# Dense expert units moved around the block lists, placement from the last token tile, two banks for the gate-up product

## The edit

The first 16 dense units stand ahead of the ranks, 10 between the ranks and the two products that spread the list of blocks, and 6 between those and placement; none stand within placement. All 32 rotate through banks 0 to 3. Placement goes from token tile 15 down to tile 0; as tile 15 has the most rows (`highs(t)` grows with t), its products start the accumulation, and VectorE's clearing of the banks is gone. ScalarE reads all dense units ahead of its first `tok1h`. In the block pipeline the gate-up product alternates between banks 2 and 5, and waits for the product of the block before the last instead of the last one.

```diff
@@ -515,22 +515,17 @@
                 return eng.value_load(lists[0:1, b.num:b.num + 1], min_val=0, max_val=E - 1)
             return (b.word >> (EBITS * b.in_word)) & (E - 1)
 
-        PX, PDH, PGU, PDY, PH = 0, 1, 2, 3, 4
+        PX, PDH, PGU, PDY, PH = 0, 1, (2, 5), 3, 4
         MIN_STEPS = NT + 1
-        DUNITS, DEARLY = NT * ND // 2, 10 * ND // 2
+        DUNITS = NT * ND // 2
+        BEFORE_RANKS, BEFORE_ROWS = 8 * ND // 2, 13 * ND // 2
 
         class DenseUnit:
 
             def __init__(self, k):
                 self.k, self.t, self.pair, self.ring = k, k // (ND // 2), k % (ND // 2), k % 2
-                self.bank = k % 4 if k < DEARLY else (4, 7)[k % 2]
+                self.bank = k % 4
                 self.h = dense_h[:, k * 2 * INTER:(k + 1) * 2 * INTER].rearrange("p (e n) -> p e n", e=2)
-
-        def dense_late(t):
-
-            per = ND // 2
-            k = DEARLY + (t - 1) // 2 * per
-            return [DenseUnit(n) for n in range(k, k + per)] if t > 0 and t % 2 == 1 and k < DUNITS else []
 
         def pipeline(eng, steps, stages, words=False, beside_tiles={}, written_out=False):
 
@@ -566,6 +561,10 @@
 
             return P * (t + 1) // LOW
 
+        def placed_tiles():
+
+            return [(n, NT - 1 - n) for n in range(NT)]
+
         def experts_tensor(eng, F):
             L = F.ln
             for i in range(NT // U):
@@ -584,7 +583,7 @@
 
             def dense_gate_up(d):
                 if d.k >= 4:
-                    eng.wait_ge(F.dense_act, d.k - 3 if d.k < DEARLY else d.k - 1)
+                    eng.wait_ge(F.dense_act, d.k - 3)
                 for k in range(KC):
                     ins = eng.matmul(ps[:, d.bank, 0:2 * GU], xnT[:, k, d.t * P:(d.t + 1) * P],
                                      wgu_sb[:, k, d.pair * 2 * GU:(d.pair + 1) * 2 * GU], start=k == 0, stop=k == KC - 1)
@@ -592,7 +591,7 @@
 
             eng.wait_ge(L.xt, NT)
             eng.wait_ge(s_wgu, 16 * (F.n + 1))
-            for k in range(DEARLY):
+            for k in range(BEFORE_RANKS):
                 dense_gate_up(DenseUnit(k))
 
             eng.wait_ge(F.told, F.ACT)
@@ -606,28 +605,30 @@
             for t in range(NT):
                 ins = eng.matmul(ps[:, 6, 0:ES], ones_bf[:, :], act_bf[:, t, :], start=t == 0, stop=t == NT - 1)
             ins.then_inc(F.made, 1)
+            for k in range(BEFORE_RANKS, BEFORE_ROWS):
+                dense_gate_up(DenseUnit(k))
 
             eng.wait_ge(F.told, F.ROWS)
             for q in range(2):
                 eng.matmul(ps[:, 7, q * P:(q + 1) * P], ones_r[:, :], v_diag[:, q, :], start=True, stop=True)
                 ins = eng.matmul(ps[0:1, 6, q * P:(q + 1) * P], lists_f[:, q:q + 1], ident[:, :], start=True, stop=True)
             ins.then_inc(F.made, 1)
-
-            for t in range(NT):
-                eng.wait_ge(F.low1h, t + 1)
-                eng.wait_ge(F.tok1h, t + 1)
+            for k in range(BEFORE_ROWS, DUNITS):
+                dense_gate_up(DenseUnit(k))
+
+            eng.wait_ge(F.dense_act, DUNITS)
+            for n, t in placed_tiles():
+                eng.wait_ge(F.low1h, n + 1)
+                eng.wait_ge(F.tok1h, n + 1)
                 h = highs(t)
                 for q in range(PARTS):
 
                     ins = eng.matmul(ps_flat[0:4 * h, q * 4 * LOW:(q + 1) * 4 * LOW],
-                                     tok1h[:, t % 2, q, 0:h, :].rearrange("p y e -> p (y e)"),
-                                     low1h[:, t % 2, q, :, :].rearrange("p x e -> p (x e)"),
-                                     start=False, stop=False, skip_group_check=True)
+                                     tok1h[:, n % 2, q, 0:h, :].rearrange("p y e -> p (y e)"),
+                                     low1h[:, n % 2, q, :, :].rearrange("p x e -> p (x e)"),
+                                     start=n == 0 and q % 2 == 0, stop=n == NT - 1, skip_group_check=True)
                 ins.then_inc(F.used1h, 1)
-                for d in dense_late(t):
-                    dense_gate_up(d)
-
-            eng.wait_ge(F.dense_act, DUNITS)
+
             eng.wait_ge(F.told, F.PICK)
             eng.wait_ge(F.entries, 1)
             for half in range(2):
@@ -665,10 +666,10 @@
             def gate_up(b):
                 e = expert_of(eng, b)
                 eng.wait_ge(F.xgT, b.num + 1)
-                if not (isinstance(b.num, int) and b.num < 1):
-                    eng.wait_ge(F.h, b.num)
+                if not (isinstance(b.num, int) and b.num < 2):
+                    eng.wait_ge(F.h, b.num - 1)
                 for k in range(KC):
-                    ins = eng.matmul(ps[:, PGU, 0:GU], xgT[:, b.u % 2, k * P:(k + 1) * P],
+                    ins = eng.matmul(ps[:, PGU[b.u % 2], 0:GU], xgT[:, b.u % 2, k * P:(k + 1) * P],
                                      wgu_sb[:, k, ds(e * GU, GU)], start=k == 0, stop=k == KC - 1)
                 ins.then_inc(F.gu, 1)
 
@@ -707,17 +708,15 @@
                 eng.activation(dense_g[:, d.ring, :, :], gu[:, :, 0, :], ACT.Silu)
                 eng.activation(dense_u[:, d.ring, :, :], gu[:, :, 1, :], ACT.Copy).then_inc(F.dense_act, 1)
 
-            for k in range(DEARLY):
+            for k in range(DUNITS):
                 dense_out(DenseUnit(k))
-            for t in range(NT):
-                eng.wait_ge(F.high1h, t + 1)
-                wait_past(eng, F.used1h, t - 1)
+            for n, t in placed_tiles():
+                eng.wait_ge(F.high1h, n + 1)
+                wait_past(eng, F.used1h, n - 1)
                 h = highs(t)
-                eng.activation(tok1h[:, t % 2, :, 0:h, :], high1h[:, t % 2, :, 0:h, :], ACT.Copy,
+                eng.activation(tok1h[:, n % 2, :, 0:h, :], high1h[:, n % 2, :, 0:h, :], ACT.Copy,
                                scale=cc("tok1")[:, t:t + 1])\
                    .then_inc(F.tok1h, 1)
-                for d in dense_late(t - 1):
-                    dense_out(d)
             steps = loaded(eng, F)
             if F.n == 0:
                 eng.wait_ge(F.made, F.PICKED)
@@ -734,7 +733,7 @@
                 eng.wait_ge(F.gu, b.num + 1)
                 if not (isinstance(b.num, int) and b.num < 2):
                     eng.wait_ge(F.h, b.num - 1)
-                eng.activation(sg[:, b.u % 2, :], ps[:, PGU, 0:INTER], ACT.Silu).then_inc(F.silu, 1)
+                eng.activation(sg[:, b.u % 2, :], ps[:, PGU[b.u % 2], 0:INTER], ACT.Silu).then_inc(F.silu, 1)
 
             def copy_h(b):
                 eng.wait_ge(F.h_t, b.num + 1)
@@ -815,9 +814,6 @@
             reduce(col["sum"], all_(val), ALU.add)
             inverse(col["sum"][:, :], col["rsum"][:, :])
             eng.tensor_tensor(all_(cw), all_(val), token_cols(col["rsum"]), ALU.mult).then_inc(F.told, 1)
-
-            eng.wait_ge(F.dense_act, DEARLY)
-            did(eng.memset(ps[:, 0:4, :], 0.0))
 
             eng.wait_ge(F.made, F.RANKS)
             did(eng.tensor_copy(rank_i[:, :], ps[:, 5, 0:NT * ES]))
@@ -873,13 +869,13 @@
                 return a[:, t, :].rearrange("p (q e) -> p q e", e=4).unsqueeze(2).broadcast_to([P, PARTS, n, 4])
             def every_part(lo, n):
                 return numbers[:, lo:lo + n, :].unsqueeze(1).broadcast_to([P, PARTS, n, 4])
-            for t in range(NT):
+            for n, t in placed_tiles():
                 h = highs(t)
-                wait_past(eng, F.tok1h, t - 1)
-                eng.tensor_tensor(high1h[:, t % 2, :, 0:h, :], by_four(high_f, t, h), every_part(1, h), ALU.is_equal)\
+                wait_past(eng, F.tok1h, n - 1)
+                eng.tensor_tensor(high1h[:, n % 2, :, 0:h, :], by_four(high_f, t, h), every_part(1, h), ALU.is_equal)\
                    .then_inc(F.high1h, 1)
-                wait_past(eng, F.used1h, t - 1)
-                eng.tensor_tensor(low1h[:, t % 2, :, :, :], by_four(low_f, t, LOW), every_part(0, LOW), ALU.is_equal)\
+                wait_past(eng, F.used1h, n - 1)
+                eng.tensor_tensor(low1h[:, n % 2, :, :, :], by_four(low_f, t, LOW), every_part(0, LOW), ALU.is_equal)\
                    .then_inc(F.low1h, 1)
 
             eng.wait_ge(F.used1h, NT)
@@ -927,7 +923,7 @@
                 if not (isinstance(b.num, int) and b.num < 2):
                     eng.wait_ge(F.h_t, b.num - 1)
                 eng.scalar_tensor_tensor(out=hh[:, b.u % 2, :], in0=sg[:, b.u % 2, :], scalar=xg[:, b.u, ds(e + D, 1)],
-                                         in1=ps[:, PGU, INTER:GU], op0=ALU.mult, op1=ALU.mult).then_inc(F.h, 1)
+                                         in1=ps[:, PGU[b.u % 2], INTER:GU], op0=ALU.mult, op1=ALU.mult).then_inc(F.h, 1)
 
             def copy_y(b):
                 if not (isinstance(b.num, int) and b.num < RING):
```

## The program it belongs to

```python
x = x + attn_a(layernorm(x)); x = x + ffn(layernorm(x))
x = x + attn_b(layernorm(x)); x = x + ffn(layernorm(x))

def ffn(x, gate_weight, gate_up_proj, down_proj, alpha):   # 2048 tokens, 32 experts, hidden 256, inter 96
    probs = softmax(x @ gate_weight.T)
    topv, topi = top_k(probs, 8)                            # normalised, those under 0.05 dropped,
    ...                                                     # weights normalised again -> combine[token, expert]
    for each expert e:
        g, u = split(x @ w_gu[e].T)
        out += (silu(g) * u) @ w_d[e].T * combine[:, e]
```

## The kernel as it stood

| | |
|---|---|
| time before, median of 3 runs | 1253.26 us (1252.25 to 1256.29) |
| time of the profiled execution | 1253.05 us |
| its span | 1251.3 us |
| mean granted TensorE clock over the span | 0.878 |
| PE busy | 935.1 us (75%) |
| POOL busy | 727.9 us (58%) |
| DVE busy | 665.8 us (53%) |
| ACT busy | 493.7 us (39%) |
| second mixture-of-experts layer: gate-up weights landed | 891.6 us |
| its placement on TensorE, first to last product | 935.9 to 977.3 us |
| its first gather begins, last scatter-add of the chain lands | 986.1 us, 1228.2 us |

### Its profile

The page is one execution under the profiler, slowest core; times in us unless marked ns, Lnnn a source line. Parts: engine busy times, 40 slices in busy tenths (PEclk is TensorE's granted clock), DMA queues, the critical chain, the costliest instruction groups (busy, mean ns, idle before and its releaser), DMA issues.

```text
span 1251.3 us, 24119 instructions
## 1 busy us (share of the span) xinstructions
PE 935.1 (75%) x6492; PEld 731.3 (58%) x6493; DVE 665.8 (53%) x2496; ACT 493.7 (39%) x1221; POOL 727.9 (58%) x796
## 2 busy tenths in 40 slices
PE   5879566777868606999999999987559477887860
PEld 4676345656656405777777777767335365665640
DVE  4356673323333237888888888874646432333232
ACT  2224233232323224667676676762224132322220
POOL 1013154888888774666666666662122578888874
PEclk9978797898898858999999999995679699889885
DMA  9940002555555560000000000002400145555557
GB/s 341 298 164 19 1 0 53 89 90 86 88 87 89 79 156 1 1 2 2 2 2 1 2 2 2 2 2 90 188 1 1 29 86 87 88 87 88 90 76 217
DMA packets 59838, 87.27 MB, mean 70 GB/s; under 512 B 9984, under 2 KB 54272, under 8 KB 59136
## 3 DMA queue, kind: packets, MB, share of 16 engines
q0 software_dynamic: 28416, 41.24, 20.0%
q1 hardware_dynamic: 30608, 43.14, 10.2%
q10 hardware_dynamic: 720, 1.65, 0.4%
HBM read 50.73 MB, written 35.27 MB: 69 GB/s over the span
## 4 chain that ended last, share of the span: by engine, by line
PE 23%; DMA 13%; DVE 13%; issue 9%; POOL 2%; ACT 1%; DVEq 1%; POOLq 0%; SPq 0%; ACTq 0%
DMA acc<-yo,sidx 11%; DVE ps L1475 4%; PE ps L1300 4%; PE ps L589 4%; PE ps L1270 3%; PE ps L1285 3%; PE ps L1229 2%; DMA wgu_sb<-wgu 1%; DVE top L1475 1%; PE ps L1233 1%; PE ps L1244 1%; PE ps L1238 1%; PE ps L671 1%; PE ps L1240 1%; DVE seen_q L1454 1%
## 5 line engine op out<-in xcount | busy, mean ns | idle before, releaser
L1006 POOL DMA_INDIRECT acc<-yo,sidx x148 | 234.8, 1587 | 51.4 <-issue 31.5
L1475 DVE CUSTOM_DVE_ANT_0 ps<-ps,cst 128x256 f32<-128x256 f32 x512 | 205.9, 450 | 48.4 <-PE ps L1270 46.8
L1570 POOL TENSOR_SCALAR_AFFINE_SELECT expd<-expd 128x512 f32<-128x512 f32 x256 | 158.4, 637 | 104.7 <-ACT expd L1418 100.4
L671 PE MATMUL ps<-wgu_sb,xgT 128*128 x592 | 150.4, 383 | 60.5 <-DVE hh L929 44.2
L996 POOL DMA_INDIRECT xg<-table,gidx x148 | 146.1, 987 | 71.2 <-issue 30.1
L1418 ACT ACTIVATE expd<-ps 128x512 f32<-128x512 f32 x256 | 148.0, 603 | 75.5 <-PE ps L1285 74.5
L671 PEld LDWEIGHTS ps<-wgu_sb,xgT 128*128 128x128 f32 x592 | 107.3, 216 | 85.7 <-issue 85.3
L935 DVE COPY sidx<-idx 128x1 uint32 (+1 forms) x148 | 22.7, 154 | 223.6 <-DMA acc<-yo,sidx 223.6
L731 ACT ACTIVATE xgT<-ps 128x256 f32<-128x256 f32 x148 | 56.9, 385 | 199.4 <-PE ps L662 199.2
L976 POOL TENSOR_TENSOR dense_h<-dense_g,dense_u 128x192 f32<-128x192 f32 x64 | 39.3, 614 | 142.2 <-ACT dense_u L708 142.2
L662 PE MATMUL ps<-ident,xg 128*128 128x128 f32 x296 | 65.3, 305 | 58.7 <-DMA xg<-table,gidx 58.0
(11 more groups left out here) (221 smaller groups left out, 2010.1 us busy)
## 6 DMA issues: line engine op xcount, KB each, us to landing
wgu_sb<-wgu SPq DMA_DIRECT2D x2, 6144.0 KB, 17.9
acc<-zeros SPq DMA_DIRECT2D x4, 2176.0 KB, 28.4
table<-xn SPq DMA_DIRECT2D x8, 512.0 KB, 2.9
expd<-acc SPq DMA_DIRECT2D x8, 512.0 KB, 6.4
xnT<-acc SPq DMA_DIRECT2D x16, 256.0 KB, 7.0
wd_sb<-wd SPq DMA_DIRECT2D x1, 3072.0 KB, 31.9
xg<-table,gidx POOLq DMA_INDIRECT x148, 2.9
acc<-yo,sidx POOLq DMA_INDIRECT x148, 3.8
```

The lines of the kernel that those rows point to most:

```text
L671: ins = eng.matmul(ps[:, PGU, 0:GU], xgT[:, b.u % 2, k * P:(k + 1) * P], wgu_sb[:, k, ds(e * GU, GU)], start=k == 0, stop=k == KC - 1)
L1006: eng.indirect_dma_start(out=F.accs[b.u % NACC], out_offset=bass.IndirectOffsetOnAxis(ap=sidx[:, b.u:b.u + 1], axis=0), in_=yo[:, b.u, :], ...
L1475: eng.tensor_tensor_reduce(out=scores, in0=scores, in1=cc(f"mask{at.slot}"), scale=1.0, scalar=-BIG, op0=ALU.add, op1=ALU.max, accum_out=t ...
L1570: eng.affine_select(out=e, in_=e, compare_op=ALU.is_ge, fill=0.0, base=0, pattern=[[0, 4], [-sign, P]], channel_multiplier=sign).then_inc( ...
```

## Forecast, written ahead of the run

TensorE was taken to bound placement before the change, VectorE and GpSimd's scaling after it, and GpSimd's issue the block pipeline. Gains of 3 and 1.5 us per layer, 2 x 4.5 = 9 us, gave 1244 us, between 1234 and 1252 us.

## Measured

The edit saved 1.6% of the run time.

The changed kernel takes 1234.16 us (median of 4 runs, 1232.94 to 1235.91) against 1253.52 us for the kernel before (median of 4 runs). The ratio is 0.9844, with a 95% interval from 0.9823 to 0.9864: 19.4 us less. The profiled execution took 1234.49 us, its span is 1232.8 us, and the mean granted clock 0.901 instead of 0.878.

The account below looks back on a forecast made before the run.

Parts of the forecast that it names:

- The list products stay where they are: List stage: units and clearing removed ahead, but ten units (six more, 8.3 us) fill the 8.46 us hole; products stay near 930.
- From the list products to the last `low1h` 43 us instead of 45.7, a gain of about 3 us per layer: List stage with placement: list products near 930, last `low1h` ends at 973 instead of 975.6; gain about 3 us per layer.
- list products, six units and the first `tok1h`: Start of placement: 1.9 us, 8.3 us and 1.9 us from 930, so the first `tok1h` comes at 942.
- the stretch in which GpSimd's scaling holds VectorE up: Start of placement: four VectorE products each about as long as one scaling instruction, in the first 14 us, to 956.
- the twelve steps left: Rest of placement: 12 steps in 17 us, paced by VectorE at about 1.4 us each, last `low1h` at 973.
- The better overlap is mostly paid back by the collision with GpSimd: Placement: GpSimd's four scaling instructions (12.78 us) fall on its start and slow four VectorE products, mostly cancelling the better overlap.
- The second bank shortens only the start, about 1.5 us a layer: Block pipeline: bound by GpSimd's issue, so the second gate-up bank shortens only its start, about 1.5 us per layer.
- The way to the other side: Placement: TensorE mostly idle, clock falls, remaining steps go from 1.4 to over 2 us, 1259 us; slower by over 0.3%: 0.06.

## Review

### Why the prediction was wrong

The forecast was 1244 us, between 1234 and 1252 us, from a sum of 2 x 4.5 = 9 us less: 3 us a layer from the list stage and 1.5 us from the second gate-up bank. Measured were 1234.16 us against 1253.52 us, 19.4 us less. That is at the lower edge of the range, and more than twice the forecast gain. The direction was right, and so was most of the mechanism: the filled wait, the collision of GpSimd and VectorE, the shorter start over blocks. What failed is the sum for the list stage: 3 us a layer were forecast, and without the second bank the kernel was 14.6 us faster, 7.3 us a layer.

**Main cause.** The gain comes from dense units that fill TensorE's wait for VectorE's block list. Before, TensorE sat idle for 8.46 us there in each of two layers, and did twelve dense units later, inside placement, on the path. After the change ten units run in that wait (four taken from ahead of the ranks, six from placement) and only six stand between list and placement. With the wait left open and all else kept, the kernel took 1252.28 us against 1251.96 us before (ratio 1.0003, 0.9992 to 1.0013): without the filled wait, moving the units out of placement, dropping the clearing and adding a bank bring nothing together. These moves also bring GpSimd's scaling to the start of placement, which costs about 4.3 us a layer by the estimate below; what moving the units would bring without that cost has not been run. From list products to first gather that kernel even took 60.1 and 59.1 us in the two layers, against 57.1 and 56.2 us before and 49.7 and 49.3 us after the change; what the bank and the ranks without clearing gave had to make up for it. (The filled wait with placement left as it was has not been run.)

**"The list products stay where they are": held.** The forecast was that four units fewer ahead of the ranks and no clearing gain nothing, as ten units then stand ahead of the list products. From the first dense product to the first list product it took 39.4 and 38.2 us before, and 37.9 and 36.9 us after. Two other kernels with the same 26 units ahead of the list products (one without the second bank, one with the scaling cut to one column) took 38.4 and 37.7, and 38.4 and 38.2 us; the kernel before with only the bank added took 37.8 and 38.3 us. The means are 38.4 us for the old order and 37.9 us for the new one, so about half a microsecond is the change's and the rest differs from execution to execution.

**"From the list products to the last `low1h` 43 us instead of 45.7, a gain of about 3 us per layer": this step failed.** The second layer took 39.7 us, and up to the first gather the two layers became 7.4 and 6.9 us shorter. Without the second bank, so by this part alone, the kernel was 14.6 us faster than before, where 6 were forecast. Three terms of the sum were each too large, and a fourth was left out:
- list products, six units and the first `tok1h`: 12.1 us forecast, 11.2 measured, as TensorE was not idle ahead of them and its granted clock stayed at 1.00 (six units in 8.01 us, list products in 1.32 us instead of 1.9);
- the stretch in which GpSimd's scaling holds VectorE up: 14 us forecast, 13.1 measured (928.93 to 942.07), with four products in it as forecast;
- the twelve steps left: 17 us forecast, 15.4 measured. As placement goes from the last tile down, the widest `high1h` (up to 0.6 us) are made ahead of placement or under the scaling, and what VectorE still has to pace are the narrow ones (0.50 falling to 0.19 us). The forecast used the same 1.4 us for any step;
- behind the last `low1h`, where nothing was forecast: 9.6 us to the first gather instead of 10.6. TensorE's last placement step took 0.93 instead of 1.67 us and the pick product 1.46 instead of 2.18 us. From the last `low1h` to the first gather its granted clock was 0.75, where it was 0.50 before. TensorE had sat idle for 5.58 us ahead of the last step in the kernel before, and for 0.17 us after the change. The rows before:

```profile
975.64 1.67 PE L622 MATMUL ps<-low1h,tok1h 128*128 128x256 f16 x7 [5.58 <-DVE low1h L882]
...
980.34 2.18 PE L635 MATMUL ps<-pick,entries 128*64 128x172 f16 x14 [3.03 <-DVE entries L890]
```

**"The better overlap is mostly paid back by the collision with GpSimd": the mechanism is right, "mostly" is not.** VectorE's `high1h` and `low1h` read two tensors in SBUF, and each waited out about one of GpSimd's scaling instructions: four of them took 3.08 to 3.64 us, where with the scaling cut to one column they took 0.53 to 1.09 us. That is worth 9.5 and 9.4 us in the two layers after the change, by the kernel with the scaling cut. Before, two such products were hit (3.17 and 3.64 us against about 0.6 and 1.08), 5.1 us. By this estimate the change pays about 4.3 us a layer for moving the collision to the start of placement, and still keeps about 7. The Trainium skill, SBUF — State Buffer, section "Who interferes with whom", says that a VectorE instruction with two SBUF inputs contends with a GpSimd instruction that reads SBUF, that the ports they share are an exclusive lock, and that the order of issue decides which of the two waits. The traces agree: VectorE waits in the products of 3.1 to 3.6 us above, and GpSimd in the pair of 3.85 us shown further down.

**"The second bank shortens only the start, about 1.5 us a layer": right in kind, and right or somewhat small in size.** From the start of the first to the end of the last scatter-add the loop over blocks took 233.43 us before and 233.29 us after in the first layer; most blocks take 3.19 us there, GpSimd's gather and scatter-add and the 0.30 us ahead of each. With the bank alone the kernel was 2.8 us faster (ratio 0.9978, 0.9964 to 0.9991); taken away from the changed kernel it cost 0.39% or 4.9 us, by a difference of two ratios whose intervals are each about as wide. The first scatter-add came 17.1 to 17.9 us after the first gather with the bank alone, and 19.3 to 20.5 us after it without. In the profiled execution of the changed kernel the second layer shows no gain there (19.7 us), where TensorE waits 2.04 us for one gather to land; the other kernels with two banks do not show this.

**The way to the other side, a lower clock that turns steps from 1.4 to over 2 us: did not happen.** The granted clock did fall under the collision (0.76 from 927.1 to 942.0 us) but was back at 0.90 over the rest of placement, and each of the last ten steps waits for VectorE's `low1h`, not for TensorE's products (0.93 to 0.96 us).

### What to carry to other kernels

Look for the engine that waits on a short serial chain of another engine, and put independent work of its own stream exactly there. Here the work in the wait was nearly free (the list products came no later), and TensorE went on at a granted clock of 1.00. When work is moved, ask what else it releases: here the last dense unit released GpSimd's scaling into VectorE's most sensitive stretch, which still costs 9.5 us a layer. Size a stage of unequal steps from its own rows, since the order of the steps decides which of them end up behind the bound.

### What the runs showed that was not expected

- The open wait cost more than its length. With TensorE idle for 7.27 us ahead of the list products, the twelve units behind them took 17.34 us, 1.45 us each; twelve at the pace of the ten in the changed kernel (13.15 us) would take 12/10 of that, 15.8 us. The granted clock was 0.62 in the first 6.7 us, so partly at the lower of the two levels (1.2 and 2.4 GHz).
- The delay goes both ways. A pair of GpSimd's small dense products beside VectorE's first one-hot products took 3.85 us, where others take 0.59 us each:

```profile
922.65 3.85 POOL L972 TENSOR_TENSOR dense_h<-dense_g,dense_u 128x192 f32<-128x192 f32 x2 [0.60 <-ACT dense_u L709]
```

- In the kernel before, VectorE's `entries` products (L890, one input in PSUM and one in SBUF) ran beside the last scaling instruction at 0.68 us each, the same as after the change with GpSimd idle (2.12 us for three in both). That only products with two inputs in SBUF are held up fits this, and was not tried by itself.
